# Value products of two key tiles taken together, six places for probabilities, four raw q and k buffers

### Which function is being tuned?

```python
xn = _layernorm(x)
# attention and experts, on xn
h = _rmsnorm(xn, attn_norm_w)
q, k, v = h @ w_q, h @ w_k, h @ w_v          # 16, 4 and 4 heads of 16
q, k = _apply_rope(q, cos, sin), _apply_rope(k, cos, sin)
logits = einsum("bqhd,bkhd->bhqk", q, repeat(k)) * scale
attn = softmax(where(causal, logits, -inf))
s = xn + einsum("bhqk,bkhd->bqhd", attn, repeat(v)) @ w_o
hm = _rmsnorm(s, moe_norm_w)
gate_logits = hm @ gate_w                     # 256 x 8, top 2 of 8
s = s + sum_over_top2(score * ((silu(hm @ w1[e]) * (hm @ w3[e])) @ w2[e]))
# feed-forward branch, on xn
f = ((silu((xn @ gate_w.T) * gate_s) * ((xn @ up_w.T) * up_s)) @ down_w.T) * down_s
out = x + s * silu(f)
```

### What was edited?

The value products of two key tiles now stand together behind the score of every even key tile; the odd ones have none. `pexp` gets two more places (`pexp_more`, in memory that `hmT` and `qkT` use at other times), so an exponential waits for a value product three steps back instead of two. `qk` has four buffers instead of two and takes the rotated result too, `rb` two instead of four, `rr` two instead of one. VectorE does `part_rest(2j-2)` ahead of `part_low(2j-3)`. The router's weight is no longer padded from 8 to 128 columns.

```diff
@@ attention_plan
         plan.append(("score", g, c, kt))
-        if kt:
-            plan.append(("value", g, c, kt - 1))
-        elif before:
-            plan.append(("value", *before, (before[1] + 1) * CT - 1))
+        if kt % 2 == 0:
+            last = (g, c, kt) if kt else (*before, (before[1] + 1) * CT) if before else None
+            if last:
+                plan += [("value", *last[:2], last[2] - 2), ("value", *last[:2], last[2] - 1)]
...
-    plan.append(("value", NKV - 1, CHUNKS - 1, CHUNKS * CT - 1))
+    plan += [("value", NKV - 1, CHUNKS - 1, CHUNKS * CT - n) for n in (2, 1)]
@@ buffers
-        wgate = pair("wgate", [P, KD, P])
+        wgate = pair("wgate", [P, KD, NE])
...
+            [("pexp_more", [P, 2, KD, CHUNKS, CH], F32)])
...
-            [("qk", [P, 2, QK], F32), ("ra", [P, 2, QK], F32), ("rb", [P, 4, QK], F32),
-             ("rr", [P, 3, P], F32)])
+            [("qk", [P, 4, QK], F32), ("ra", [P, 2, QK], F32), ("rb", [P, 2, QK], F32),
+             ("rr", [P, 2, 3, P], F32)])
...
+        def exps(n):
+            n %= 6
+            return pexp[:, n, :, :] if n < 4 else pexp_more[:, n - 4, :, CHUNKS - 1, :]
@@ ScalarE
-                    if i >= 2:
-                        act.wait_ge(ra_done.sem, ra_done.at(b, i - 1))
-                        act.wait_ge(rb_done.sem, rb_done.at(b, i - 1))
+                    if i >= 4:
+                        act.wait_ge(parts_ps.sem, parts_ps.at(b, i - 3))
...
-                            if order[s] >= 2:
-                                act.wait_ge(pv_done.sem, pv_done.at(b, order[s] - 1))
+                            if n == 4:
+                                for here in (stack_in[0][1], stack_in[1][1]):
+                                    act.wait_ge(here.sem, here.at(b, here.per))
+                            if order[s] >= 3:
+                                act.wait_ge(pv_done.sem, pv_done.at(b, order[s] - 2))
@@ VectorE
-                    if i >= 4:
-                        dve.wait_ge(parts_ps.sem, parts_ps.at(b, i - 2))
+                    if i:
+                        dve.wait_ge(rope_done.sem, rope_done.at(b, i))
...
-                        nc.vector.tensor_tensor(rb[:, n % 4, :], ra[:, s, :], rb[:, n % 4, :], ALU.add)\
+                        nc.vector.tensor_tensor(qk[:, n % 4, :], ra[:, s, :], rb[:, s, :], ALU.add)\
...
-                    if i:
-                        dve.wait_ge(parts_out.sem, parts_out.at(b, i))
+                    if i >= 2:
+                        dve.wait_ge(parts_out.sem, parts_out.at(b, i - 1))
...
+                    if 1 <= j <= TILES // 2:
+                        part_rest(2 * j - 2)
                     if 2 <= j <= TILES // 2 + 1:
                         part_low(2 * j - 3)
-                    if 1 <= j <= TILES // 2:
-                        part_rest(2 * j - 2)
```

More of the change, by code:

```diff
@@ L288, in build @@
             [("below_gu", [P, CT, D], F32), ("gu_hi", [P, 3, CH], F32R), ("gu_lo", [P, 3, CH], F32R)])
-        ((qkT,), (hmT_hi, hmT_lo)) = shared(
+        ((qkT,), (hmT_hi, hmT_lo), (pexp_more,)) = shared(
             [("qkT", [P, 9, L], BF16)],
-            [("hmT_hi", [P, KD, L], F32R), ("hmT_lo", [P, KD, L], F32R)])
+            [("hmT_hi", [P, KD, L], F32R), ("hmT_lo", [P, KD, L], F32R)],
+            [("pexp_more", [P, 2, KD, CHUNKS, CH], F32)])
         ((ao, ot), (qk, ra, rb, rr)) = shared(
             [("ao", [P, TILES, D], F32), ("ot", [P, 2, CH], F32)],
-            [("qk", [P, 2, QK], F32), ("ra", [P, 2, QK], F32), ("rb", [P, 4, QK], F32),
-             ("rr", [P, 3, P], F32)])
+            [("qk", [P, 4, QK], F32), ("ra", [P, 2, QK], F32), ("rb", [P, 2, QK], F32),
+             ("rr", [P, 2, 3, P], F32)])
         low_row = sgf[0:1, 0, 0:P]
@@ L406, in build @@
             ("wo", wo, KD * D, None),
-            ("wgate", wgate, KD * P, "norm_m"),
+            ("wgate", wgate, KD * NE, "norm_m"),
             ("wg1", wg1, KD * NE * INTER, "norm_m"),
@@ L530, in _ @@
                 elif name == "wgate":
-                    sp.wait_ge(consts, 4)
-                    sp.dma_start(s.rearrange("p (k n) -> p k n", k=KD)[:, :, 0:NE],
+                    sp.dma_start(s.rearrange("p (k n) -> p k n", k=KD),
                                  gate_w.rearrange("(k p) n -> p k n", p=P)).then_inc(i, 16)
@@ L655, in _ @@
                            allow_small_or_imprecise_dtypes=True).then_inc(consts, 1)
-            pool.wait_ge(w_lo_done, SLOT_OF["wgate"] + 1)
-            nc.gpsimd.memset(stage_w[:, SLOT_OF["wgate"], 0:KD * P], 0.0).then_inc(consts, 1)
             pool.wait_ge(w_lo_done, len(staged))
@@ L675, in rope @@
                     cos = cos_t[:, i, :].rearrange("p (a r h) -> p a r h", a=1, h=1)
-                    for o, s in zip(blocks(ra[:, i % 2, :]), blocks(qk[:, i % 2, :])):
+                    for o, s in zip(blocks(ra[:, i % 2, :]), blocks(qk[:, i % 4, :])):
                         last = nc.gpsimd.tensor_tensor(o, s, cos.to_broadcast(list(o.shape)), ALU.mult)
@@ L721, in body @@
                             wait_apart(pool, exp_done.sem, exp_done.at(b, n + 1))
-                            v = pexp[:, n % 4, :, 0:P]
+                            v = exps(n)[:, :, 0:P]
                             nc.gpsimd.affine_select(out=v, in_=v, compare_op=ALU.is_ge, fill=0.0, base=0,
@@ L774, in take_qkv @@
                     act.wait_ge(qkv_ps.sem, qkv_ps.at(b, i + 1))
-                    if i >= 2:
-                        act.wait_ge(ra_done.sem, ra_done.at(b, i - 1))
-                        act.wait_ge(rb_done.sem, rb_done.at(b, i - 1))
+                    if i >= 4:
+                        act.wait_ge(parts_ps.sem, parts_ps.at(b, i - 3))
                     if i == 0:
                         act.wait_ge(ratt_done.sem, ratt_done.at(b, 0))
-                    nc.scalar.activation(qk[:, i % 2, :], ps_spare[:, 0, 0:QK], ACT.Copy, scale=ratt[:, i:i + 1])
+                    nc.scalar.activation(qk[:, i % 4, :], ps_spare[:, 0, 0:QK], ACT.Copy, scale=ratt[:, i:i + 1])
                     nc.scalar.activation(vt[:, i, :, 0:HD],
@@ L792, in part_mid @@
                     act.wait_ge(pr_done.sem, pr_done.at(b, i + 1))
-                    nc.scalar.activation(qkT[:, 3:6, i * P:(i + 1) * P], rr[:, :, :], ACT.Copy)\
+                    nc.scalar.activation(qkT[:, 3:6, i * P:(i + 1) * P], rr[:, i % 2, :, :], ACT.Copy)\
                         .then_inc(pmid_done.sem, 1)
@@ L875, in body @@
                             act.wait_ge(st_ps.sem, st_ps.at(b, n + 1))
-                            if order[s] >= 2:
-                                act.wait_ge(pv_done.sem, pv_done.at(b, order[s] - 1))
-                            nc.scalar.activation(pexp[:, n % 4, :, 0:w], ps_main[:, 2 * pr:2 * pr + 2, 0:w], ACT.Exp,
+                            if n == 4:
[3 more added lines that the diff above has]
+                                act.wait_ge(pv_done.sem, pv_done.at(b, order[s] - 2))
+                            nc.scalar.activation(exps(n)[:, :, 0:w], ps_main[:, 2 * pr:2 * pr + 2, 0:w], ACT.Exp,
                                                  scale=SCALE).then_inc(exp_done.sem, 1)
@@ L981, in _ @@
             dve.wait_ge(small_in, 16 * 7)
-            dve.wait_ge(consts, 4)
+            dve.wait_ge(consts, 3)
             def body(b):
@@ L1008, in rope @@
                         dve.wait_ge(qkv_out.sem, qkv_out.at(b, n + 1))
-                        for dst, src in zip(blocks(rb[:, n % 4, :]), blocks(qk[:, s, :])):
+                        for dst, src in zip(blocks(rb[:, s, :]), blocks(qk[:, n % 4, :])):
                             dst, src = (v.rearrange("p a (e two) h -> p a e two h", two=2) for v in (dst, src))
@@ L1023, in part_rest @@
                     dve.wait_ge(phi_done.sem, phi_done.at(b, i + 1))
-                    if i:
-                        dve.wait_ge(parts_out.sem, parts_out.at(b, i))
-                    nc.vector.tensor_tensor(rr[:, :, :], ps_spare[:, 1, 0:3 * P].rearrange("p (a t) -> p a t", a=3),
+                    if i >= 2:
+                        dve.wait_ge(parts_out.sem, parts_out.at(b, i - 1))
+                    nc.vector.tensor_tensor(rr[:, i % 2, :, :], ps_spare[:, 1, 0:3 * P].rearrange("p (a t) -> p a t", a=3),
                                             qkT[:, 0:3, i * P:(i + 1) * P], ALU.subtract).then_inc(pr_done.sem, 1)
@@ L1031, in part_low @@
                     t = slice(i * P, (i + 1) * P)
-                    nc.vector.tensor_tensor(qkT[:, 6:9, t], rr[:, :, :], qkT[:, 3:6, t], ALU.subtract)\
+                    nc.vector.tensor_tensor(qkT[:, 6:9, t], rr[:, i % 2, :, :], qkT[:, 3:6, t], ALU.subtract)\
                         .then_inc(parts_out.sem, 1)
@@ L1312, in turn_parts @@
                     for n, at in enumerate((0, P, QK - P)):
-                        last = nc.tensor.transpose(ps_spare[:, 1, n * P:(n + 1) * P], rb[:, i % 4, at:at + P],
```

(5 more changed lines are left out.)

### What did one profiled run look like?

How to read it: one execution, slowest core, us unless ns; L and a number is a source line. 1 busy time by engine, 2 the same in 40 slices (tenths; PEclk the granted TensorE clock), 3 DMA queues, 4 the chain that set the end, 5 groups by cost and what they waited for, 6 DMA issues and landing times.

```text
span 1208.6 us, 18882 instructions
## 1 busy us (share of the span) xinstructions
PE 1074.2 (89%) x6848; PEld 651.5 (54%) x6880; DVE 854.8 (71%) x1908; ACT 582.0 (48%) x905; POOL 342.0 (28%) x569
## 2 busy tenths in 40 slices
PE   1488999999998999899998999989999899999997
PEld 1455334358875434337886543435887543433786
DVE  7678887655677888845666888864566788884565
ACT  3451664653344456573426266565334445657342
POOL 6233311122542231122434231112254223112242
PEclk9999999999999999999999999999999999999999
DMA  5465000000119100000024700000011910000002
GB/s 140 116 74 59 2 2 1 19 18 1 53 53 117 17 2 1 2 19 18 18 84 57 80 2 2 1 19 13 6 53 53 112 22 2 1 1 19 19 18 70
DMA packets 49918, 41.31 MB, mean 34 GB/s; under 512 B 9824, under 2 KB 49312, under 8 KB 49824
## 3 DMA queue, kind: packets, MB, share of 16 engines
q1 hardware_dynamic: 49824, 40.08, 18.5%
HBM read 19.74 MB, written 4.19 MB: 20 GB/s over the span
## 4 chain that ended last, share of the span: by engine, by line
PE 64%; DVE 19%; ACT 5%; issue 4%; DMA 3%; SPq 3%; POOL 2%; DVEq 0%; ACTq 0%; POOLq 0%
PE ps_main L1277 18%; PE ps_acc L1277 11%; PE ps_spare L1339 10%; PE ps_acc L1537 10%; PE ps_main L1511 7%; DVE mxa L1042 6%; PE ps_spare L1277 2%; ACT pexp L878 2%; DMA qs<-qkT 2%; DVE sgf L1097 2%; DVE mxb L1042 2%; PE ps_spare L1343 2%; PE ps_spare L1361 1%; SPq L575 1%; DVE qkT L1032 1%
## 5 line engine op out<-in xcount | busy, mean ns | idle before, releaser
L878 ACT ACTIVATE pexp<-ps_main 128x1024 f32<-128x1024 f32 (+3 forms) x384 | 293.0, 809 | 191.3 <-PE ps_main L1511 189.0
L1042 DVE TENSOR_REDUCE mxa<-ps_spare 128x1 f32<-128x512 f32 (+3 forms) x432 | 271.7, 665 | 59.4 <-PE ps_spare L1343 32.0
L1339 PE MATMUL ps_spare<-ks,qs 96*128 96x512 bf16 (+3 forms) x768 | 226.7, 334 | 44.9 <-DVE mxa L1042 32.9
L723 POOL TENSOR_SCALAR_AFFINE_SELECT pexp<-pexp 128x256 f32<-128x256 f32 x256 | 103.3, 409 | 422.9 <-ACT pexp L878 420.5
L1339 PEld LDWEIGHTS ps_spare<-ks,qs 96*128 96x128 bf16 x768 | 73.4, 97 | 224.5 <-DVE mxa L1042 118.1
L1511 PE MATMUL ps_main<-qs,ks 99*128 99x512 bf16 (+3 forms) x768 | 175.8, 327 | 4.2 <-ACT pexp L878 4.0
L1537 PE MATMUL ps_acc<-pexp,vt 128*32 128x512 f32 (+3 forms) x1536 | 164.4, 500 | 0.7 <-POOL pexp L723 0.7
L731 POOL TENSOR_TENSOR gu_lo<-sgm,gu_hi 128x512 fp32r<-128x512 f32 x64 | 83.1, 1298 | 205.1 <-ACT gu_hi L897 205.1
L1042 DVE TENSOR_REDUCE mxb<-ps_spare 128x1 f32<-128x384 f32 (+3 forms) x176 | 109.3, 639 | 29.5 <-PE ps_spare L1343 26.8
L897 ACT ACTIVATE gu_hi<-sgm 128x512 fp32r<-128x512 f32 x64 | 40.4, 632 | 166.0 <-DVE sgm L1258 166.0
L1511 PEld LDWEIGHTS ps_main<-qs,ks 99*128 99x128 bf16 x768 | 63.8, 98 | 68.1 <-ACT pexp L878 33.2
(11 more groups left out here) (218 smaller groups left out, 2084.2 us busy)
## 6 DMA issues: line engine op xcount, KB each, us to landing
xr<-in_L_attn_x_dram SPq DMA_DIRECT2D x100, 128.0 KB, 2.1
qs<-qkT SPq DMA_DIRECT2D x96, 128.0 KB, 7.8
out_dram<-x SPq DMA_DIRECT2D x16, 256.0 KB, 2.3
ks<-qkT SPq DMA_DIRECT2D x48, 64.0 KB, 6.7
stage_w<-in_L_attn_w_dram SPq DMA_DIRECT2D x4, 512.0 KB, 6.3
stage_w<-in_L_attn_w_dram SPq DMA_DIRECT2D x1, 1024.0 KB, 6.4
stage_w<-in_L_ffn_gate_w_dram SPq DMA_DIRECT2D x1, 704.0 KB, 5.9
stage_w<-in_L_ffn_up_w_dram SPq DMA_DIRECT2D x1, 704.0 KB, 7.3
```

The lines of the kernel that those rows point to most:

```text
L723: nc.gpsimd.affine_select(out=v, in_=v, compare_op=ALU.is_ge, fill=0.0, base=0, pattern=[[0, 2], [1, P]], channel_multiplier=-1)\
L878: nc.scalar.activation(pexp[:, n % 4, :, 0:w], ps_main[:, 2 * pr:2 * pr + 2, 0:w], ACT.Exp, scale=SCALE).then_inc(exp_done.sem, 1)
L1042: last = nc.vector.reduce_max(dst, ps_spare[:, bank_of(s), 0:nj * kn].rearrange("p (j n) -> p j n", j=nj), AX_X)
L1339: ins = nc.tensor.matmul(o, qs[0:SROWS, c, g * GH + j, (qt - c * CT) * P:(qt - c * CT + 1) * P], ks[0:SROWS, g, k0:k0 + kn], start=True, s ...
```

### How long did it take before?

| | |
|---|---|
| median of 3 runs | 1211.27 us |
| profiled execution, its time | 1210.49 us |
| profiled execution, its span | 1208.6 us |
| TensorE (PE) busy | 1074.2 us (89%) |
| VectorE (DVE) busy | 854.8 us (71%) |
| ScalarE (ACT) busy | 582.0 us (48%) |
| GpSimd (POOL) busy | 342.0 us (28%) |
| mean granted TensorE clock | 0.993 of full |
| exponentials (L878), 384 | 293.0 us, 809 ns each |
| maxima over `ps_spare` into `mxa` (L1042), 432 | 271.7 us, 665 ns each |
| value products (L1537), 1536 | 164.4 us busy |

### What happened to the run time?

The kernel now needs 1.6% more time.

The kernel became slower: median 1230.59 us over 4 runs (1223.55 to 1234.08) against 1210.8 us before (1209.49 to 1211.84); ratio 1.0157, 95% interval 1.0111 to 1.0203. The profiled execution took 1230.44 us with a span of 1228.7 us, 20.1 us above the span before.

What follows compares the result with a forecast made beforehand. The prediction took TensorE to set the pace. From 1211.3 us it subtracted 12 us for the rotation and added 6 us for attention, giving about 1205 us, range 1192 to 1216 us.

Steps and rivals of the forecast that it cites:

- 12 us won in the rotation: Rotation stage: four raw buffers and the new VectorE order win 2.5 to 3.5 us per sequence, about 12 us over four.
- 6 us lost in attention: Attention: TensorE waits for VectorE in odd segments, for exponentials in the last group; 1 to 2 us lost per sequence.
- a few words for this group: Last group of attention: the next score waits for the exponentials instead of for VectorE; no size of its own.
- The expected wait for VectorE's maxima: Attention, odd segments: holding only a score and its maxima, TensorE is done sooner than VectorE and waits for it.
- The wait at the turning: Rotation: TensorE waited 2.9 us at the turning for the rest of the tile before; the new VectorE order shortens it.
- Side steps land between the two values: Attention: with three or more side steps in a segment, one lands between the two values; only the last group has them adjacent.
- The other side: Attention: uneven segments cost 0.3 us per pair of key tiles, 28 us over four sequences, about 1227 us; chance of slower 0.23.

### Why was the prediction wrong?

It forecast 1205 us (1192 to 1216), with 12 us won in the rotation and 6 us lost in attention. The kernel took 1230.6 us. The two mechanisms were named and both acted. The loss in attention was 28.5 us and so almost five times the 6 us, and about 10 us of it came with falls of TensorE's clock, which the sum had at nothing.

**Main cause of the outcome.** The value products in pairs leave TensorE's work uneven: two values after the score of an even key tile, none after an odd one. With one value behind every score, and all else of the change kept, the kernel took 1202.6 us, so the pairing alone costs 28 us. With one value behind every score but two key tiles late it took 1201.5 us: not the delay but the unevenness costs. In the traces, attention grew from 514.4 to 542.9 us in sum over four sequences, and two of its eight groups hold nearly all of that: the group of key head 1 with the second half of the queries, where TensorE waits for VectorE's maxima (104.5 to 117.8 us), and the last group, where it waits for ScalarE's exponentials (about 15 us more).

**"1 to 2 us lost per sequence in attention, about 6 us" failed.** It was 28.5 us. In the last group, which has no maxima, 14.9 us became 17.5 us at full clock, since TensorE's wait for exponentials rose from 1.0 to 3.0 us and a router step waited 0.6 us for VectorE; the prediction had a few words for this group and no term of its own. With the exponentials cut to half width the same group took 15.0 us with pairs and 13.3 us with single values, so a part of the gap went with them and a part stayed. Single values in that group alone brought the kernel from 1230.6 to 1212.4 us; by the traces the group itself gave 15.5 us of that. The expected wait for VectorE's maxima came as well, but in one group and not in all: at full clock the group of key head 1 with the second half of the queries took 25.6 us before and 27.6 us with pairs, with 4.0 us of waits for maxima into `mxa` instead of 1.7 (those into `mxb` fell by 0.7 us). VectorE also does residual and norm steps of the first half of the tokens in that group; that this is why the loss sits there is an argument, no run took them away. Moving maxima from odd to even segments helped little (1226.8 us, with runs that overlap those of the full pairing): it took 1.6 us a sequence from the wait on `mxa` and gave 1.6 us to the wait on exponentials.

**The granted clock was left out.** TensorE's clock fell to 0.50 in attention for 27 us in all (seven falls, six of 3.4 us and one of 6.8 us) instead of for 6.8 us (two falls). The last group shows the price cleanly: 19.2 us in the three sequences with a fall, 17.5 us in the one without. In the group of key head 1 a fall of 3.4 us cost 1.1 us before the change and 1.5 us with pairs. An estimate from these prices gives about 10 us for the added falls, of the 28.5; TensorE's busy time for the same products grew by 8.3 us. All of these falls came with no single wait of TensorE above 1.5 us in attention; before one of them it had been busy 2.85 of 4.10 us, before another, in an earlier group of the same sequence, 1.67 of 4.00 us. The stretch like the first two sequences later, busy 3.05 of 4.30 us, brought no fall, so it does not come every time. More idle time went with more half clock, but not strictly. With TensorE idle for 54 to 57 us in attention (full pairing, and the same with moved maxima) the clock was at half for 27 us. With 37 us idle it was so for 7 us before the change and for 14 us with single values everywhere, and with 31 us idle (single values and half exponentials) for 14 us again. No run here varied the idle time alone, so this link is an argument and the cause of a single fall stays open. The Trainium skill, "TensorE: Matmul & The Clock Gate", section "A second HAM failure mode: psum-queue depth-cycling", tells of a kernel in which the engine "micro-idles between MM groups frequently enough" that the clock swings between its two levels. The traces here agree in this much, with waits of at most 1.5 us and falls to 0.50; that the waits bring the falls is not shown.

**"About 12 us won in the rotation" was right in kind, too high in size for the changed kernel.** Everything outside attention took 685.8 us instead of 694.2, 8.4 us less, and the four stretches from the first projection to the first score, where the rotation lies, took 294.4 us instead of 298.9, 4.5 us less. ScalarE's 5.6 us wait for a raw buffer vanished and the projection's wait fell from 2.8 to 0.8 us in a sequence. The wait at the turning, which the new VectorE order was to shorten, stayed (2.9 us before, 2.8 us after), and part of the gain turned into a new wait. The DMAs that stack q and k began 1.7 us earlier after the first projection (22.4 against 24.1 us) and TensorE had less left to do meanwhile, so in the second sequence it stood 2.2 us for them instead of 0.6. The estimate counted the waits that go and not the one behind them. With single values and the rest of the change the kernel gained 8.6 us in all.

**"Side steps land between the two values" was right.** In the groups with maxima a product for a maximum stood between the two values of a pair, and each value held TensorE 1.00 us as before. In the last group, where nothing lay between, the distance was 0.88 us, a gain of 0.12 us, small beside the waits.

**The other side.** The prediction named 0.3 us per pair, 28 us in all, as the way to a slower kernel, with 1227 us. The sum came out so, 28.5 us, but by luck and not pair by pair: nearly all of it fell on eight of the 24 pairs of a sequence, those of two groups, and about 10 us of it came with the clock. The range ended at 1216 us and did not hold it. The last group should have been summed by itself: its ScalarE was busy 13.3 of 15.5 us before, so there was little room for an uneven deal.

### What carries over to other kernels?

Grouping work on the engine that sets the pace needs a check of what stands between two groups: in the last group here, with two sets of banks between TensorE and ScalarE, two values in a row left ScalarE without scores, and then scores in a row made TensorE wait for it, though the products stayed the same. Sum such a change for each stretch by itself, first where a second engine is nearly full (13.3 of 15.5 us here), and not by an average over the stage. Extra raw buffers ended a wait that the trace had shown (5.6 us in a sequence), and all of the change but the pairing gained 8.6 us; what the buffers give by themselves was not measured, nor what the six places for probabilities do.

### What was not expected of the hardware?

Idle pieces of TensorE that are all short can come with a halved clock: 27 us at half clock in attention instead of 6.8 us, with waits of which none was above 1.5 us. A fall over two value products (3.61 us instead of 1.92) cost the whole 1.7 us in a group with little slack. The run with the last group in single order had a wider spread (1206.78 to 1214.45 us over 10 runs), and its fastest run had the highest mean clock, 0.997 against about 0.99.
